# Attention scores by halves of the rows, in two PSUM banks with one buffer

### Which function is being tuned?

```python
q = (x @ Wq.T + bq).reshape(B, S, 8, 16) + ocr_bias
k = (x @ Wk.T + bk).reshape(B, S, 8, 16)
scores = einsum('bqhd,bkhd->bhqk', q, k) / sqrt(16)
scores = scores + band          # 0.1 where |query - key| <= 5, else 0
attn = softmax(scores, axis=-1)
out = einsum('bhqk,bkhd->bqhd', attn, v).reshape(B, S, 128) @ Wo.T + bo
```

### What does the change do?

The score products become four of 64 rows: for each image one over rows 0 to 63 (head pairs 0 and 1) and one over rows 64 to 127 (head pairs 2 and 3). Each half writes its 196 columns to its own PSUM bank, and the two banks (`spair`) hold one pair's scores, so there is one buffer: a pair's scores wait for the subtraction of the pair just before it. Keys are masked for two head pairs by a new small mask, `hpmask`. The band product is split in two. VectorE reads both banks in one instruction. In the tail, the router's logits of chunk 0 come after turn 16 instead of before it, and wait for the last subtraction.

```diff
-        khead = sb("khead", [P, 2, 2, HP, SEQ])
+        khead = sb("khead", [P, 2, 2, 2, SEQ])
+        hpmask = sb("hpmask", [P, 2])
...
+        spair = ctx.enter_context(nc.psum_tensor("spair", [P, 2, 512], F32))
+        bank = [spair[:, i - 2, :] if i in (2, 3) else ctx.enter_context(nc.psum_tensor(f"bank{i}", [P, 512], F32)) for i in range(8)]
...
-                ("variance", 2), ("logits", 0), ("attend", 16), ("norm", 2), ...
+                ("variance", 2), ("attend", 16), ("logits", 0), ("norm", 2), ...
...
-                if n >= 2:
-                    pe.wait_ge(sshift_ready, j - 1)
-                pe.matmul(b_s[s][:, 0:CW], bandq[:, :], bandk[:, :], start=True, stop=False)
+                if n >= 1:
+                    pe.wait_ge(sshift_ready, j)
+                for half in range(2):
+                    pe.matmul(b_s[half][:, 0:CW // 2], bandq[:, :], bandk[:, 0:CW // 2], start=True, stop=False)
                 for m in range(2):
-                    last = pe.matmul(b_s[s][:, 0:CW].rearrange("p (h m k) -> p h m k", h=HP, m=2)[:, :, m, :],
-                                     qdiag[:, s, m, :, :].rearrange("p a b -> p (a b)"), khead[:, s, m, :, :], start=False, stop=(m == 1))
+                    for half in range(2):
+                        rows = slice(half * P // 2, (half + 1) * P // 2)
+                        last = pe.matmul(b_s[half][:, 0:CW // 2].rearrange("p (h m k) -> p h m k", h=2, m=2)[:, :, m, :],
+                                         qdiag[rows, s, m, :, :].rearrange("p a b -> p (a b)"), khead[rows, s, m, :, :], start=False, stop=(m == 1))
...
-                    pe.wait_ge(sshift_ready, PAIRS - 1)
+                    pe.wait_ge(sshift_ready, PAIRS)
...
-                sc = b_s[s][:, 0:CW].rearrange("p (a b) -> p a b", a=HEADS)
+                sc = spair[:, :, 0:CW // 2].rearrange("p h (a b) -> p h a b", a=HEADS // 2)
...
-                pool.tensor_tensor(khead[:, s, :, :, :], bcast(k, 2, HP), bcast(bcast(c_(C_HP, HP), 1, 2), 3, SEQ),
+                pool.tensor_tensor(khead[:, s, :, :, :], bcast(k, 2, 2), bcast(bcast(hpmask[:, :], 1, 2), 3, SEQ),
...
+                    pool.tensor_tensor(hpmask[:, :], c_(C_HP, 2), c_(C_HP + 2, 2), ALU.add).then_inc(hpmask_ready, 1)
```

More of the change, by code:

```diff
@@ L148, in build @@
         result = xman
-        bank = [ctx.enter_context(nc.psum_tensor(f"bank{i}", [P, 512], F32)) for i in range(8)]
+        spair = ctx.enter_context(nc.psum_tensor("spair", [P, 2, 512], F32))
+        bank = [spair[:, i - 2, :] if i in (2, 3) else ctx.enter_context(nc.psum_tensor(f"bank{i}", [P, 512], F32)) for i in range(8)]
         bA, bB = (bank[2], bank[1], bank[5], bank[0]), (bank[3], bank[4], bank[6], bank[7])
@@ L167, in build @@
         half_ready = sem("half_ready")
+        hpmask_ready = sem("hpmask_ready")
         bq1_ready, qbias_ready, band_ready = sem("bq1_ready"), sem("qbias_ready"), sem("band_ready")
@@ L250, in build @@
         TAIL = (("attend", 13), ("upper", 0), ("fetch", 15), ("attend", 14), ("upper", 1), ("project", 2), ("attend", 15),
-                ("variance", 2), ("logits", 0), ("attend", 16), ("norm", 2), ("upper", 2), ("attend", 17), ("choose", 0),
+                ("variance", 2), ("attend", 16), ("logits", 0), ("norm", 2), ("upper", 2), ("attend", 17), ("choose", 0),
                 ("gate_up", 0), ("attend", 18), ("project", 3), ("centre", 3), ("choose", 1), ("scale", 0), ("logits", 2),
@@ L819, in shift @@
                 dve.wait_ge(scores_mm, j + 1)
-                sc = b_s[s][:, 0:CW].rearrange("p (a b) -> p a b", a=HEADS)
-                dve.tensor_reduce(smax[:, s, :], sc, AX_X, ALU.max).then_inc(smax_ready, 1)
+                sc = spair[:, :, 0:CW // 2].rearrange("p h (a b) -> p h a b", a=HEADS // 2)
+                dve.tensor_reduce(smax[:, s, :].rearrange("p (h a) -> p h a", h=2), sc, AX_X, ALU.max).then_inc(smax_ready, 1)
                 dve.wait_ge(smax_ready, j + 1)
@@ L824, in shift @@
                     dve.wait_ge(probs_ready, j - 1)
-                dve.tensor_tensor(sshift[:, s, :].rearrange("p (a b) -> p a b", a=HEADS), sc, bcast(smax[:, s, :], 2, SEQ),
+                dve.tensor_tensor(sshift[:, s, :].rearrange("p (h a b) -> p h a b", h=2, b=SEQ), sc, bcast(smax[:, s, :].rearrange("p (h a) -> p h a", h=2), 3, SEQ),
                                   ALU.subtract).then_inc(sshift_ready, 1)
@@ L980, in first_fetch @@
                     pool.wait_ge(s_consts, 16)
+                    pool.tensor_tensor(hpmask[:, :], c_(C_HP, 2), c_(C_HP + 2, 2), ALU.add).then_inc(hpmask_ready, 1)
+                    pool.wait_ge(hpmask_ready, 1)
                     pool.wait_ge(pads_ready, 1)
```

### What did one profiled run look like?

How to read it: one execution, slowest core, us unless ns; L and a number is a source line. 1 busy time by engine, 2 the same in 40 slices (tenths; PEclk the granted TensorE clock), 3 DMA queues, 4 the chain that set the end, 5 groups by cost and what they waited for, 6 DMA issues and landing times.

```text
span 357.1 us, 7184 instructions
## 1 busy us (share of the span) xinstructions
PE 325.7 (91%) x1862; PEld 274.3 (77%) x1862; DVE 236.8 (66%) x472; ACT 207.7 (58%) x488; POOL 265.3 (74%) x296
## 2 busy tenths in 40 slices
PE   3999878988888759899999999999999999999994
PEld 2543436766656548799999999999999999999992
DVE  0224788767756897666766766676676677667665
ACT  1117765775774455565666666566566656656662
POOL 2000358987663456799999999999999999999992
PEclk9999999999999759999999999999999999999999
DMA  8930000010000015895655655756645646546102
GB/s 301 383 98 2 0 0 2 2 45 0 2 2 0 1 40 148 217 223 135 170 149 140 179 128 145 182 120 156 175 119 169 166 122 178 148 133 179 45 0 90
DMA packets 15596, 40.12 MB, mean 112 GB/s; under 512 B 2136, under 2 KB 11360, under 8 KB 15584
## 3 DMA queue, kind: packets, MB, share of 16 engines
q1 hardware_dynamic: 15584, 39.98, 41.1%
HBM read 38.76 MB, written 1.20 MB: 112 GB/s over the span
## 4 chain that ended last, share of the span: by engine, by line
POOL 29%; PE 19%; issue 18%; DVE 13%; ACT 10%; DMA 3%; SPq 3%; POOLq 2%; ACTq 1%; DVEq 1%
POOL hid L1049 23%; DVE prod L908 5%; POOL wl L1007 4%; ACT act_g L726 4%; PE bank L345 3%; DMA pat<-patches 3%; SPq L315 2%; PE bank L410 2%; PE bank L441 2%; PE bank L419 2%; ACT wh L634 2%; PE bank L430 1%; PE bank L464 1%; PE bank L376 1%; DVE rstd L803 1%
## 5 line engine op out<-in xcount | busy, mean ns | idle before, releaser
L1049 POOL TENSOR_TENSOR hid<-prod,pat 128x392 f32<-128x392 f32 x128 | 145.8, 1159 | 14.5 <-DVE prod L908 12.9
L914 DVE TENSOR_TENSOR hidl<-hid,hidh 128x392 fp32r<-128x392 f32 x132 | 92.4, 700 | 64.0 <-ACT hidh L732 64.0
L732 ACT ACTIVATE hidh<-hid 128x392 fp32r<-128x392 f32 x132 | 69.5, 526 | 69.1 <-POOL hid L1049 68.9
L523 PE MATMUL bank<-x2h,wh 128*128 128x392 f32 x264 | 94.1, 357 | 0.7 <-ACT logits L710 0.5
L525 PE MATMUL bank<-x2h,wl 128*128 128x392 f32 x264 | 91.1, 345 | 0.0
L524 PE MATMUL bank<-x2l,wh 128*128 128x392 f32 x264 | 91.0, 345 | 0.0
L908 DVE TENSOR_TENSOR prod<-bank,act_g 128x392 f32<-128x392 f32 x132 | 73.4, 556 | 2.6 <-ACT act_g L726 2.4
L726 ACT ACTIVATE act_g<-bank 128x392 f32<-128x392 f32 x132 | 64.6, 489 | 15.2 <-PE bank L525 12.8
L523 PEld LDWEIGHTS bank<-x2h,wh 128*128 128x128 f32 x264 | 50.3, 191 | 5.3 <-issue 0.7
L524 PEld LDWEIGHTS bank<-x2l,wh 128*128 128x128 f32 x264 | 50.6, 192 | 0.0
L525 PEld LDWEIGHTS bank<-x2h,wl 128*128 128x128 f32 x264 | 50.4, 191 | 0.0
(11 more groups left out here) (125 smaller groups left out, 408.4 us busy)
## 6 DMA issues: line engine op xcount, KB each, us to landing
pat<-gate_scratch SPq DMA_DIRECT2D x60, 392.0 KB, 5.2
wraw<-experts SPq DMA_DIRECT2D x33, 192.0 KB, 2.4
pat<-patches SPq DMA_DIRECT2D x3, 1176.0 KB, 11.9
pat<-gate_scratch SPq DMA_DIRECT2D x16, 98.0 KB, 2.8
pat<-patches SPq DMA_DIRECT2D x2, 588.0 KB, 4.7
out<-xman SPq DMA_DIRECT2D x4, 196.0 KB, 2.1
wts<-weights SPq DMA_DIRECT2D x1, 691.0 KB, 6.5
cst<-consts SPq DMA_DIRECT2D x1, 520.5 KB, 6.7
```

The costliest lines, as they stand in the source:

```text
L523: pe.matmul(b[:, 0:CW], wh[:, hs, a:a + P], x2h[:, c, :], start=True, stop=False)
L732: act.activation(hidh[:, c, :], hid[:, c % 2, :], ACT.Copy).then_inc(hidh_ready, 1)
L914: dve.tensor_tensor(hidl[:, c, :], hid[:, c % 2, :], hidh[:, c, :].bitcast(F32), ALU.subtract).then_inc(hidl_ready, 1)
L1049: pool.tensor_tensor(hid[:, c % 2, :], prod[:, c % 2, :], gate, ALU.mult).then_inc(hid_ready, 1)
```

### What were the times without the change?

| | before |
|---|---|
| time, median of 3 runs | 359.85 us (359.68 to 360.19) |
| the profiled execution: its time, its span | 358.9 us, 357.1 us |
| TensorE products, busy share of the span | 325.7 us, 91% |
| VectorE | 236.8 us, 66% |
| ScalarE | 207.7 us, 58% |
| GpSimd | 265.3 us, 74% |
| 62 to 70 us (attention): TensorE, VectorE, ScalarE, GpSimd busy of 8.00 us | 7.53, 5.62, 5.91, 7.75 us |
| 78 to 86 us (attention): the same | 6.68, 6.67, 5.15, 6.29 us |

### Did it help?

Change in run time: +0.98%.

| | before | after |
|---|---|---|
| time, median | 359.76 us (359.07 to 360.19, 4 runs) | 363.25 us (363.12 to 368.75, 4 runs) |
| the profiled execution: its time, its span | 358.9 us, 357.1 us | 363.27 us, 361.5 us |
| mean granted TensorE clock of that execution | 0.98 | 0.958 |
| GpSimd busy | 265.3 us | 260.9 us |

The ratio is 1.0098, 95% interval 1.0077 to 1.0118: slower by 3.5 us. In four more runs of the changed kernel the times were 363.09, 368.43, 369.0 and 369.3 us; its eight runs lie at two levels, 363.1 to 363.3 us with a mean clock of 0.958 and 368.4 to 369.3 us with 0.936 to 0.940, and the ratio above is that of the lower level.

The account below looks back on a forecast made before the run. No single engine was taken as full all the time; VectorE and ScalarE set a 2.43 us pair, with TensorE and GpSimd close. A loss of about 1.0 less 0.3 us gave 360.5 us, range 358.6 to 362.3.

Parts of the forecast that it names:

- The scores wait for the subtraction, and the projection stands behind them on the in-order TensorE: Output-projection loop: scores wait for the subtraction ending at 83.23, 1.26 us later, delaying weighing, transposes and projection behind them.
- other ways than shorter products: Output-projection loop: 0.3 us returns through a wait the projection already had, and the next scores save another 0.3.
- About 0.3 us a turn comes back by shorter products: Output-projection loop: score products as two halves, possibly side by side, take 0.4 to 0.8 us instead of 0.83.
- GpSimd's relief gives 0.3 us: Key mask on GpSimd shortens from 0.84 to about 0.45 us, taking 0.3 us off the total loss.
- No loss in the steady stretch: Steady 2.43 us pairs: scores start at 64.13, not 63.45, yet are ready by about 65.2, before VectorE's 65.44.
- the sum: Attention loop: some 0.35 us lost a turn, about 1.0 for two turns and tail, less 0.3 for GpSimd: 0.7 us.

### Why was the prediction wrong?

The measured loss is 3.5 us (363.25 against 359.76 us). The main cause in the traced run is the clock of TensorE, which fell to half twice in the attention, for 3.4 and nearly 7 us; the two output projections in those stretches took 2.29 and 2.82 us instead of 1.5 to 1.6. VectorE's residual additions, one for each chunk, show what that is worth. Counted from the first token normalisation ahead of the attention, the third of them came 5.8 us later than before the change. With the one-buffer wait alone, the old products and a full clock it came 1.8 us later; in the changed kernel with seven extra products ahead of each wait before a projection, in the run in which the clock stayed full that long, 1.3 us. So 4.0 to 4.5 us of the 5.8 go with the clock and the rest with the wait; some 2 us came back later. In the three other runs of the changed kernel at 363.1 to 363.2 us the mean clock was 0.958 as in the traced one; no run of the kernel before, beside the variants, was below 0.969.

What made the clock fall is in part argued. Both things that the change brought seem to bear on it, the gaps of one buffer and the products of 64 rows: with the gaps and the old products it did not fall in the attention in two traces; with the gaps and products of 128 rows by 98 columns it fell in the one trace; with 64 rows and no gaps it fell in one trace and not in the other.

- *The scores wait for the subtraction, and the projection stands behind them on the in-order TensorE.* Right, and near in size: I wrote 1.26 us of delay, of which 0.3 and 0.3 us would come back in the same turn by other ways than shorter products. The wait was 1.97 us of idle time, and with the wait alone two turns grew by 0.60 and 0.37 us.
- *About 0.3 us a turn comes back by shorter products.* Not so from the products by themselves. Their records shrank from 0.83 to 0.69 us, but the two band products and the later start behind them made it 1.06 us against 1.08 us from first to last. The Trainium skill, "TensorEngine Tiling (Array Packing)", Key Properties, says that changing the tiling mode drains TensorE and that tiles can run in parallel. The trace agrees as far as it shows them: with the same two band products ahead, the first score product starts 0.37 us after the first band product with 64 rows and 0.28 us with 128 rows, and eight half-height records take 0.69 us where two groups of four, made to follow one another, take 0.68 us each.
- *GpSimd's relief gives 0.3 us.* Right that it is small. The mask went from 0.84 to 0.51 us. After the third projection about 2.1 us of the distance came back in the traced run; the next maximum over scores followed the residual by 1.25 us instead of 1.84, the scores no longer waiting for the mask, and the rest includes the new order of the tail, which no run isolated.
- *No loss in the steady stretch.* Nearly right at full clock: the maximum over scores came 0.67 us behind the kernel before in the first pair and 0.98 in the seventh. In another run of the changed kernel the clock fell in that stretch too (64 to nearly 78 us), and that run took 369.0 us.
- **The step that failed is the sum's silent assumption that TensorE keeps the clock of the trace before.** All durations were taken from rows at a granted clock of 1.00, and the range of 358.6 to 362.3 us had no case in which it falls. The runs showed that in the changed kernel it does fall in the attention, for some 10 us in the traced run, and that this costs 4.0 to 4.5 us up to the third projection.

What stays open: how the 3.5 us divide between wait and clock in runs without a trace. The wait alone took 360.67 and 361.02 us in its two traced runs, 1.1 and 1.4 us more than the kernel before it ran beside, but its median over ten runs was 362.68 us, 3.1 us more, and mean clocks of 0.960 to 0.973 do not sort those times. So the wait may cost more than the traces show, in a place that no trace caught. The part of the 64 rows in the falls is open too: two buffers and 64 rows gave 362.8 to 364.3 us in three runs and 373.3 to 377.9 us in three, the same order with 128 rows 361.3 to 361.7 us in four. No variant had 64 rows, overlapping halves and two buffers, for which four free banks would be needed; it wasn't tried.

### What carries over to other kernels?

Before a change makes TensorE's products smaller in rows or puts waits ahead of them, look at the granted clock stretch by stretch: durations read at full clock hold only if the clock holds, and every product behind a fall is slow, also those that the change never touched. Giving up a buffer to save time on an engine that is not the last to arrive exchanges a slack that costs nothing for a wait that does. When times of one kernel split into levels, compare the mean clocks first, and take more than one trace before naming a place.

### What did the runs show of the hardware?

- The clock fell under back-to-back products in one run: with 64-row score products and no idle time between TensorE's records it went to 0.50 at about 62.6 us and stayed there to about 93 us, TensorE being busy 12.00 of 12.00 us in the two stretches from 58 to 82 us (the run took 377.88 us). In another run of the same program (364.18 us) it stayed at 1.00 throughout the attention, as it did with the same order of 128-row products.
- Gaps of 1.96 and 1.78 us ahead of the scores did not bring it down in two traces of the kernel with 128-row products of 196 columns. With 64-row products (gaps of 1.97 and 1.78 us) it fell inside or within 1 us behind them, and with 128 rows by 98 columns it fell behind gaps of 1.13, 1.72 and 1.53 us.
- Two halves of 64 rows do overlap (eight records in 0.69 us; two groups of four that follow one another take 0.68 us each), and 128-row products cut from 196 to 98 columns lose by it (0.83 to 1.05 us for the same columns in all).
- One program had two levels of time 5 us apart from run to run on the same chip (363.09 and 368.4 to 369.3 us). The traces, one at each level (363.27 and 369.0 us), show a fall of the clock from 64 to nearly 78 us in the slower run alone; it makes some 4.2 of the 5.7 us between their spans (the first residual is 5.1 us later, the attention's start 0.9).
